# Loading the table of message rows in five parts, behind the edge rows, in a two-layer GNN kernel

### Which function is being tuned?

```python
def _L0_gnn_ref(x, edge_index, W1, b1, W2, b2):
    src, dst = (edge_index[0], edge_index[1])
    agg = jax.ops.segment_sum(x[src], dst, num_segments=N_NODES)
    h = x + agg
    h = jax.nn.relu(h @ W1 + b1)
    return h @ W2 + b2

def _L1_gnn_ref(node_features, edge_features, W_msg, b_msg, W_upd, b_upd, eps, src, tgt):
    src_feats = node_features[src]
    msg_in = jnp.concatenate([src_feats, edge_features], axis=-1)
    messages = jax.nn.gelu(msg_in @ W_msg + b_msg)
    agg = jax.ops.segment_sum(messages, tgt, num_segments=node_features.shape[0])
    h = (1.0 + eps) * node_features + agg
    return jax.nn.gelu(h @ W_upd + b_upd)

x = _layernorm(x + _L0_gnn_ref(x, edge_index, W1, b1, W2, b2), axis=-1)
x = _layernorm(x + _L1_gnn_ref(x, edge_attr_64, W_msg, b_msg, W_upd, b_upd, eps, src, dst), axis=-1)
```

### What was edited?

The load of the whole table in front of layer 1's edge loads is taken away. After SyncE's part of each of the half steps 0, 1 and 2, which ends with the edge loads of two groups, it issues loads of 20 of the table's 100 bins: two after half step 0, two after half step 1, one after half step 2. The first hop waits for all five.

```diff
+            def load_table(c):
+
+                bins = slice(c * X_BINS, (c + 1) * X_BINS)
+                sp.dma_start(table[:, bins, :], rows_by_bin(msg_parts)[:, bins, :]).then_inc(L[1].table_landed, 16)
+
...
             def layer1():
                 sp.wait_ge(N[0].stored, 16 * (2 * turns + 1))
-                sp.dma_start(table[:, :, :], rows_by_bin(msg_parts)).then_inc(L[1].table_landed, 16)
                 sp.wait_ge(loc_t, 4)
                 sp.wait_ge(left_step, 4)
                 for g in range(2 * SLOTS):
                     load_ea(g)
                 for j in range(halves):
                     half_step(1, j, store_out)
+                    for c in (2 * j, 2 * j + 1):
+                        if c < x_chunks:
+                            load_table(c)
...
                 if at == 0 and n == 1:
-                    pe.wait_ge(s.table_landed, 16)
+                    pe.wait_ge(s.table_landed, 16 * x_chunks)
```

### What did one profiled run look like?

The page is one execution under the profiler, slowest core; times in us unless marked ns, Lnnn a source line. Parts: engine busy times, 40 slices in busy tenths (PEclk is TensorE's granted clock), DMA queues, the critical chain, the costliest instruction groups (busy, mean ns, idle before and its releaser), DMA issues.

```text
span 2983.2 us, 84499 instructions
## 1 busy us (share of the span) xinstructions
PE 2291.7 (77%) x31810; PEld 2065.0 (69%) x31810; DVE 2070.6 (69%) x4538; ACT 1724.6 (58%) x3309; POOL 2110.5 (71%) x2188
## 2 busy tenths in 40 slices
PE   3457777788877877877525788888888888888887
PEld 3347777777777777766524678777777778787876
DVE  7668888888888888875413566666666666666655
ACT  1026666666666666666412466666666666666665
POOL 6677777777777777777457777766667667666774
PEclk7578888988889888898766899999999999999999
DMA  4235555555555555555333577676677667676773
GB/s 119 99 88 127 127 130 127 130 133 125 131 122 128 138 125 126 129 134 121 71 105 77 144 162 172 155 160 159 157 162 161 156 158 166 152 163 156 162 159 83
DMA packets 714681, 402.72 MB, mean 135 GB/s; under 512 B 573425, under 2 KB 678589, under 8 KB 714030
## 3 DMA queue, kind: packets, MB, share of 16 engines
q1 hardware_dynamic: 644648, 319.56, 41.8%
q0 software_dynamic: 69632, 77.73, 13.8%
HBM read 263.09 MB, written 133.99 MB: 133 GB/s over the span
## 4 chain that ended last, share of the span: by engine, by line
PE 44%; DVE 23%; ACT 13%; issue 10%; DMA 4%; POOL 4%; DVEq 1%; SPq 0%; ACTq 0%; POOLq 0%
PE psum L1458 21%; PE psum L1723 6%; DVE pick L1131 5%; ACT away L734 4%; ACT stage L758 4%; POOL rows L650 4%; DVE pick L1128 3%; PE psum L1503 3%; PE psum L1546 3%; DMA shared<-in_edge_attr 3%; DVE in_list L1086 3%; DVE onehot L967 2%; PE psum L1524 2%; DVE slot_pick L1114 2%; PE psum L1485 2%
## 5 line engine op out<-in xcount | busy, mean ns | idle before, releaser
L650 POOL DMA_INDIRECT rows<-in_x,src_idx x896 | 894.6, 998 | 299.0 <-issue 266.2
L650 POOL DMA_INDIRECT rows<-msg_table,src_idx x896 | 848.4, 947 | 321.6 <-issue 272.2
L758 ACT CAST stage<-psum 128x384 bf16<-128x384 f32 x1200 | 536.7, 477 | 601.0 <-PE psum L1503 589.0
L1503 PE MATMUL psum<-table,slot_pick 125*128 125x192 bf16 x2400 | 410.7, 254 | 292.3 <-ACT stage L758 206.7
L1458 PE MATMUL psum<-onehot,shared 128*64 128x96 f32 x4852 | 593.0, 289 | 45.2 <-ACT shared L765 39.5
L1458 PEld LDWEIGHTS psum<-onehot,shared 128*64 128x64 f32 x4852 | 528.6, 167 | 92.2 <-ACT shared L765 50.0
L1114 DVE TENSOR_SCALAR slot_pick<-psum,part_col 125x512 bf16<-125x512 f32 x600 | 446.5, 744 | 98.3 <-PE psum L1485 96.1
L981 DVE TENSOR_TENSOR acc<-acc,psum 64x48 f32 x832 | 165.3, 199 | 465.0 <-PE psum L1458 452.2
L1546 PE MATMUL psum<-slots,pick 100*128 100x64 bf16 x9216 | 475.6, 194 | 3.6 <-issue 1.4
L734 ACT ACTIVATE away<-psum,part 128x512 f32<-128x512 f32 x384 | 262.8, 684 | 292.8 <-DVE pick L1131 292.7
L1546 PEld LDWEIGHTS psum<-slots,pick 100*128 100x128 bf16 x9216 | 423.4, 99 | 9.8 <-issue 2.6
(11 more groups left out here) (148 smaller groups left out, 3348.2 us busy)
## 6 DMA issues: line engine op xcount, KB each, us to landing
slot_rows<-stage SPq DMA_DIRECT2D x600, 192.0 KB
slots<-slot_rows SPq DMA_DIRECT2D x192, 600.0 KB
shared<-in_edge_attr SPq DMA_DIRECT2D x207, 256.0 KB
rows<-in_x,src_idx POOLq DMA_INDIRECT x896
rows<-msg_table,src_idx POOLq DMA_INDIRECT x896
x_parts<-table SPq DMA_DIRECT2D x1, 4687.5 KB
table<-msg_parts SPq DMA_DIRECT2D x1, 4687.5 KB
msg_parts<-shared SPq DMA_DIRECT2D x47, 96.0 KB
```

Source lines behind the costliest of these rows:

```text
L650: pool.indirect_dma_start(out=rows[:, h, k * d:(k + 1) * d], out_offset=None, in_=from_table, in_offset=bass.IndirectOffsetOnAxis(ap=src_i ...
L758: nc.scalar.copy(stage[:, b, part * hop_f:(part + 1) * hop_f], hop_ps[n][at % 2]).then_inc(s.staged, 1)
L1503: last = nc.tensor.matmul(hop_ps[n][at % 2][:, i * d3:(i + 1) * d3], slot_pick[:, chunk % SLOTS, c * SLOT:(c + 1) * SLOT], table[:, chunk ...
```

### What were the times without the change?

| | |
|---|---|
| median of 3 runs | 2976.49 us (2966.21 to 2978.78) |
| the profiled execution, its own time | 2985.03 us |
| its span in the trace | 2983.2 us |
| mean granted TensorE clock | 0.871 |
| PE, DVE, ACT, POOL busy | 77%, 69%, 58%, 71% |
| table<-msg_parts | 1 load, 4687.5 KB, issued at 1487.7 us |
| shared<-in_edge_attr (edge rows) | 207 loads, 256 KB each |

### What did the forecast say?

The prediction took GpSimd's gathers to set the pace from layer 1's start to half step 7's end once the 21.13 us idle stretch goes: 2976.5 - 21.5 = 2955 us, range 2944 to 2967.

### Faster or slower?

Faster: a run takes 0.7% less time than it did.

| | before | after |
|---|---|---|
| median | 2975.14 us (2966.21 to 2978.78, 4 runs) | 2954.55 us (2952.77 to 2959.05, 4 runs) |
| profiled execution, its own time | 2985.03 us | 2959.05 us |
| span in the trace | 2983.2 us | 2957.3 us |
| mean granted TensorE clock | 0.871 | 0.875 |
| start of layer 1's gathers | 1488.45 us | 1484.16 us |

The ratio of the medians is 0.993, with a 95% interval of 0.9906 to 0.9954: the kernel became 21 us faster, 0.7%.

A forecast was written before the change was run, and what follows sets the result against it.

The forecast's parts named there:

- a slow second issue: GpSimd's gathers at the start of layer 1: up to 0.95 us that may go too, besides the idle stretch.
- What bounds the stretch: From layer 1's start to half step 7's end, gathers set the pace at 1.25 us each; what follows shifts as a whole.
- The size: GpSimd's 21.13 us idle stretch in layer 1 goes, nothing replaces it: minus 21 to 22 us, to 2955 us.
- The table in time: Before layer 1's first hop: last part issued near 1555, needed near 1577, taking 9 us; margin over 10 us.
- The two pairs of parts before it: Table loads released by gathered groups, near 1510 and 1533 us; each pair needs some 18 us.
- The strongest way to a slower kernel: Table parts at 43.75 us each: three from 1533 land at 1664, 87 us after the first hop near 1577.
- the 3040 us of the forecast: Kernel time, about, if each part takes as long as the whole table and lands 87 us after the first hop.

### Why was the prediction right: the gathers no longer stop for edge rows that stand behind the table?

The main cause: at the start of layer 1 GpSimd's gathers set the pace, 1.25 us each, and before the change they stopped for 21.13 us. They may run three groups (30 us) ahead of the sums, and the first sum was held up by edge rows that had been queued behind the 4687.5 KB table and landed 43.75 us after their issue. With the edge rows in front the stop is gone, and the stretch from the first gather of layer 1 to the first load of picked rows shrank from 192.16 to 170.54 us. That is 21.62 us. The stop accounts for 20.8 of them (0.3 us stand before every gather anyway), and a slow second issue after it for 0.7 (1.03 us of idle time instead of 0.30). The time went from 2975.14 to 2954.55 us, ratio 0.993 (0.9906 to 0.9954).

- **What bounds the stretch.** The forecast said that the gathers do, up to the end of half step 7, and that everything behind shifts as a whole. It held: across eight kernels the stretch from the first gather to the first load of picked rows took 169.9 to 171.0 us plus whatever GpSimd stood idle in it. The rest, to the end, took 1302.59 us before and 1302.60 us after, though such close agreement is luck, as this part took 1291.7 to 1300.1 us in five other kernels that leave it as it was.
- **The stop, and not the late start of the others.** With the table left in front and the gathers allowed five groups ahead, the edge rows were as late as ever (45.92 us), but the stop shrank to 3.38 us and the stretch to 173.39 us; the kernel took 2963.73 us against 2977.13 for the kernel before beside it, ratio 0.9956 (0.9936 to 0.9976). TensorE waited 51.1 us for the edge rows there, 48.8 us in the kernel before, and that alone cost nothing that shows in the stretch.
- **The place, and not the split.** With all five parts in front the stop was 20.51 us and the ratio 0.9999 (0.9975 to 1.0023). With three parts in front and two behind it was 5.21 us and the kernel took 2956.68 us, ratio 0.9933 (0.9906 to 0.996): the lead of 30 us forgives most of what stands in front.
- **The size.** Forecast: 21.5 us off, 2955 us. Measured: 20.6 us off by the medians, 21.62 us by the trace. It was made up of the whole stop of 21.13 us and up to 0.95 us of a slow second issue; net of the usual gap these were 20.8 and 0.7 us. The trace bears out the size. That the median came within 1 us of the forecast is partly luck, as the interval of the ratio spans 14 to 28 us.
- **The table in time.** Here a step was mis-sized. The forecast had the last part issued 66.5 us after the first gather, as TensorE's last transpose of half step 2 releases it, and took a fifth of the whole load, 9 us, for it, with a margin of over 10 us ahead of the first hop. The last part was issued 70.4 us after the first gather (1554.52 - 1484.16) and took some 11 us, and the margin was some 7 us. The hop itself stood where it was forecast, 88.6 us after the first gather. The two pairs of parts before it were late as well: issued 27.5 and 50.1 us after the first gather, and not 21.6 and 44.6. The first pair took about the 18 us of the forecast (issued at 1511.66 us; the traffic fell from 147 to 61 GB/s near 1529). The forecast had looked only at the gathers' issue, which the table's traffic indeed leaves alone, and not at when their data arrive. Rows gathered while parts of the table were in flight came 5.6 to 5.7 us after their last issue (groups 3 and 5) instead of 2.5, and the issue of the last part waits, through group 5's sum, for such rows: those 3 us are most of the 3.9 by which it was late. GpSimd's lead of three groups hid it.
- **The strongest way to a slower kernel** was a part that takes as long as the whole table, 43.75 us, so that the table misses the first hop. It did not happen: the last part took some 11 us. But a missed hop does cost time: with the parts issued after half step 3 the hop waited 41.11 us for the table and stood 40.6 us late, GpSimd stopped for 17.19 us, and the kernel took 2974.44 us, ratio 0.9984 (0.9964 to 1.0004), which is no measurable gain. In the trace 24 of the 40.6 us were absorbed: the stretch took 187.05 us, 16.5 us more than with the change. So the 3040 us of the forecast, which let all 87 us of lateness through, were probably too high; no run had the hop as late as that.

Is the split of any use, then? One load of the whole table behind half step 0 gave a stop of 4.70 us, the stretch at 174.68 us and 2962.98 us, ratio 0.9954 (0.9936 to 0.9972). The same bytes in five parts at the same place gave no stop, 170.27 us and 2956.40 us, ratio 0.9925 (0.9894 to 0.9956). So in these two traces the split is worth 4.4 us of the stretch, and the late rows described in the last section show where they come from. The times alone don't settle it, as the two intervals overlap. That the parts are spread over three half steps was worth nothing that can be measured here.

### What carries over to other kernels?

When one engine sets the pace and may run a fixed distance ahead, a late load costs only what exceeds that lead: compare its lateness with the lead (here 43.75 us and some 6 us of work behind it, against 30 us, which leaves a stop of some 20) and look for the idle time at that engine alone. In one queue, put first what is needed first, and find for the large load that moves back both its deadline and what releases its issue. If small transfers that set the pace are in flight beside it, try cutting the large load up, and judge them by when their data are used, not by how fast they are issued.

### What did the runs show of the hardware that was not expected?

A gather's data can be held up long after its issue by a large load on another queue, and how long depends on the form of that load. Group 3's rows came 24.2 us after their last gather beside one load of 4687.5 KB, 5.6 us beside five loads of 937.5 KB queued behind one another, and group 5's came 2.5 us after it with no table in flight. (That the wait at group 3's addition was for these rows is by exclusion: TensorE's product and the buffer that the sum goes to had been ready for over 20 us beside the one load.) GpSimd's issue kept its 1.25 us per gather in all three. The page's packet counts show how the two forms differ, first the kernel with one load behind half step 0, then the one with five:

```profile
DMA packets 714681, 402.72 MB, mean 136 GB/s; under 512 B 573425, under 2 KB 678589, under 8 KB 714030
```

```profile
DMA packets 715201, 402.72 MB, mean 136 GB/s; under 512 B 573445, under 2 KB 678609, under 8 KB 714675
```

Packets of 8 KB and more number 651 with one load (714681 - 714030) and 526 with five (715201 - 714675): the difference is the 125 table rows, which go as 37.5 KB each in the one and as five pieces of 7.5 KB in the other. Beside these, the second kernel has 20 more packets under 512 bytes. Whether it is the length of the pieces or the number of loads that lets the gathers through was not separated; one load made of short pieces wasn't tried.

The Trainium skill, page "DMA: Bandwidth & Descriptors", section "Queues, rings and completion order", says that each DMA engine takes turns between the queues that have work and drains a whole packet of one, typically 9 to 17 descriptors, before it switches. By that rule longer pieces make every turn of the other queue longer, and the 24.2 against 5.6 us agree with it in direction; no run here shows the turns themselves. The same page, section "Rules for kernel authors", asks for 1 MiB or more per load where the highest bandwidth is wanted. The parts of 937.5 KB lie a little below that, and no loss shows here: five of them in front of the edge rows held the gathers up for 20.51 us and one load of 4687.5 KB for 21.13 us.
